# Eight-core recurrent and routed feed-forward layer: GpSimd's sums ahead of the scatter, a fourth staging row, transposes that lead each group, and an early load of the second tile's rows

### What is the reference?

```python
z = layernorm(x)                      # (16, 2048, 1024), eps 1e-5, no weights
# recurrence on z
r = rmsnorm(z) * norm_w
f = max(sigmoid(r @ wf.T), 0.9); v = r @ wi.T; o = sigmoid(r @ wo_attn.T)
h[t] = f * h[t-1] + (1 - f) * outer(v)    # 8 heads of 128 x 128
s = z + o * h.sum(-1)
# routed feed-forward layer on z
e = argmax(z @ W_router)              # one of 4 experts for each row
inter = gelu(z @ W1[e] + b1[e])       # 1024 -> 4096
y = layernorm(inter @ Wo + bo + z) * gamma + beta    # 4096 -> 1024
out = x + s * silu(y)
```

### Which lines change?

GpSimd issues the sums of unit n+2 before the scatter of unit n and the gathers of unit n+3. A fourth staging row is used for chunk 3 alone; the others rotate over three rows. In the slots of chunks 0 to 2 the transposes of the next slot's rows go before the product of the group. The third product of the sort (`do_S(3)`) and its evacuation move behind the first slot's transposes, and the wait for the last of the recurrence too. The first 28 chunks of the second tile's rows load during the last chunk of the first layer.

```diff
-NR = 3
+NR = 4
-PE_AT[62].append(("S", 3))
-SORT_AT = {48: 1, 51: 2, 52: 3, 53: 4, 54: 5, 55: 6, 58: 7, 59: 8, 63: 9}
+SORT_AT = {48: 1, 51: 2, 52: 3, 53: 4, 54: 5, 55: 6, 58: 7, 59: 8, 61: 9}
...
-    st = [place("st%d" % r, [128, ROW], BF16, OFF_ST + 2 * ROW * r) for r in range(NR)]
+    st = [place("st%d" % r, [128, ROW], BF16, OFF_ST + 2 * ROW * r if r < 3 else OFF_LO) for r in range(NR)]
...
+        def row(c):
+            return c if c < NR else (c - 1) % 3
...
                         sy.dma_start(out=it[0][1][:, 0:12 * TT], in_=inter[0, :, 16:28, :]).then_inc(d_it[0][1], 16)
+                        free = g_of(SL - 1, CH - 1, 5)
+                        sy.wait_ge(w_R[free % NWB], nth(free, NWB))
+                        sy.dma_start(out=it[1][0][:, :], in_=inter[1, :, 0:16, :]).then_inc(d_it[1][0], 16)
+                        free = g_of(SL - 1, CH - 1, 7)
+                        sy.wait_ge(w_R[free % NWB], nth(free, NWB))
+                        sy.dma_start(out=it[1][1][:, 0:12 * TT], in_=inter[1, :, 16:28, :]).then_inc(d_it[1][1], 16)
...
-                for t in range(1, NT):
+                sy.dma_start(out=it[1][1][:, 12 * TT:16 * TT], in_=inter[1, :, 28:32, :]).then_inc(d_it[1][1], 16)
+                for t in range(2, NT):
...
                 for n in range(NB):
+                    if n + 2 < NB:
+                        unit(n + 2)
                     scatter(n)
                     if n + 3 < NB:
                         gather_unit(n + 3)
-                    if n + 2 < NB:
-                        unit(n + 2)
...
-                for i in range(3):
-                    last = len(PJ) - 1 - i
-                    te.wait_ge(pj_F[last % 3], nth(last, 3))
-                te.wait_ge(vl_F, len(VL))
...
+                    elif n == 3:
+                        te.wait_ge(vl_F, len(VL))
...
                 for h in range(SB):
                     do_G(0, h)
+                do_S(3)
+                for i in range(3):
+                    last = len(PJ) - 1 - i
+                    te.wait_ge(pj_F[last % 3], nth(last, 3))
                 te.wait_ge(d_w1[0], 128)
                 for j in range(NSLOT):
-                    emptied_tr(TR["G", SB * j + SB - 1, 1])
                     for i in range(max(FC, SB)):
+                        if i < SB and j + 1 < NSLOT:
+                            do_G(j + 1, i)
+                        if i == 0:
+                            emptied_tr(TR["G", SB * j + SB - 1, 1])
                         if i < FC:
                             first(0, i, j)
-                        if i < SB and j + 1 < NSLOT:
-                            do_G(j + 1, i)
```

More of the change, by code:

```diff
@@ L100, in counts @@
                 vl[what] = len(vl)
+    vl["S", 3] = len(vl)
     for b in range(NBK):
@@ L273, in build_core @@
         NG1 = SL * CH * NSLOT
+        def row(c):
+            return c if c < NR else (c - 1) % 3
         def stored(r, rows):
-            return 16 * len(range(r, rows, NR))
+            return 16 * sum(row(c) == r for c in range(rows))
         with nc.Block() as block:
@@ L336, in _ @@
                         out=inter[:, :, c, :].rearrange("t p n -> p t n"),
-                        in_=st[c % NR][:, 0:T].rearrange("p (t n) -> p t n", t=NT),
-                    ).then_inc(d_st[c % NR], 16)
+                        in_=st[row(c)][:, 0:T].rearrange("p (t n) -> p t n", t=NT),
+                    ).then_inc(d_st[row(c)], 16)
                     if c == 20:
@@ L354, in _ @@
                     sy.dma_start(out=dst[:, :], in_=src[:].rearrange("(o d) -> o d", o=1).broadcast_to([128, D])).then_inc(d_rep, 16)
-                for t in range(1, NT):
+                sy.dma_start(out=it[1][1][:, 12 * TT:16 * TT], in_=inter[1, :, 28:32, :]).then_inc(d_it[1][1], 16)
+                for t in range(2, NT):
                     for h in range(2):
-                        if t >= 2:
-                            sy.wait_ge(u_R, 4 * (t - 1))
+                        sy.wait_ge(u_R, 4 * (t - 1))
                         sy.dma_start(out=it[t % 2][h][:, :], in_=inter[t, :, 16 * h:16 * h + 16, :]).then_inc(d_it[t % 2][h], 16)
@@ L734, in _ @@
                         for h in range(2):
-                            te.wait_ge(d_it[t % 2][h], 16 * (t // 2 + 1) + (16 if (t % 2 == 0 and h == 1) else 0))
+                            te.wait_ge(d_it[t % 2][h], 16 * (t // 2 + 1 + h))
                     te.wait_ge(v_uF, u - 3)
@@ L749, in gelu @@
                 if j == 0 and c >= NR:
-                    sc.wait_ge(d_st[c % NR], stored(c % NR, c))
+                    sc.wait_ge(d_st[row(c)], stored(row(c), c))
                 sc.drain()
                 sc.wait_ge(w_R[n % NWB], nth(n, NWB))
-                ins = sc.activation(st[c % NR][:, bass.ds(v, SW)], bank[W1BANKS[n % NWB]][:, 0:SW], AF.Gelu,
+                ins = sc.activation(st[row(c)][:, bass.ds(v, SW)], bank[W1BANKS[n % NWB]][:, 0:SW], AF.Gelu,
                                     bias=b1sel[:, j * IC + c:j * IC + c + 1])
@@ L869, in _ @@
                     for i in range(max(FC, SB)):
+                        if i < SB and j + 1 < NSLOT:
+                            ev_G(j + 1, i, 1)
                         if i < FC:
                             gelu(sc, 0, i, j)
-                        if i < SB and j + 1 < NSLOT:
-                            ev_G(j + 1, i, 1)
                     if j == 0:
@@ L1127, in sort9 @@
                 def sort9():
-                    v.wait_ge(vl_R, VL["S", 3] + 1)
-                    ids(idx_u[:, :], NB)
                     b3 = b1sel[:, :].rearrange("p (j c) -> p j c", j=NSLOT)
@@ L1172, in _ @@
                     do_chunk(n)
+                v.wait_ge(vl_R, VL["S", 3] + 1)
+                ids(idx_u[:, :], NB)
                 for b in range(SB, NBK):
```

### What does the profiler show before the change?

One profiled execution on the slowest core, in us unless ns is written; L12 is line 12 of the kernel. 1 busy time (PEld: TensorE's weight loads), 2 busy tenths in 40 slices (PEclk: granted clock), 3 DMA queues, 4 the chain that ended last, 5 costly groups with the idle time before them and its releaser, 6 DMA issues.

```text
span 1574.2 us, 28458 instructions; the slowest of 8 cores (1562.8 to 1574.2 us)
## 1 busy us (share of the span) xinstructions
PE 1375.8 (87%) x8148; PEld 740.4 (47%) x8148; DVE 532.7 (34%) x867; ACT 652.7 (41%) x1062; POOL 427.9 (27%) x386
## 2 busy tenths in 40 slices
PE   2878888897778499999999999999899999999950
PEld 1434444443455266666666666654344444444420
DVE  1466777778411000000000000000254555555555
ACT  4577788542444144444444444440122222222222
POOL 2001111134542010010101010002265656666654
PEclk9999999998899699999999999999999999999985
DMA  9734334192549693939476875839846546645332
GB/s 167 183 81 107 95 108 135 54 136 53 152 109 100 124 136 90 162 72 152 96 129 106 191 108 108 138 119 190 272 139 209 187 145 221 227 143 190 113 103 80
DMA packets 113255, 213.71 MB, mean 136 GB/s; under 512 B 6360, under 2 KB 80224, under 8 KB 111072
## 3 DMA queue, kind: packets, MB, share of 16 engines
q0 software_dynamic: 59904, 109.60, 37.1%
q1 hardware_dynamic: 53216, 102.31, 21.4%
HBM read 193.02 MB, written 67.11 MB: 165 GB/s over the span
## 4 chain that ended last, share of the span: by engine, by line
PE 50%; DVE 12%; POOL 11%; issue 8%; ACT 7%; DMA 6%; DVEq 5%; ACTq 1%; another core or an unknown queue 0%; POOLq 0%; SPq 0%
PE bank L682 37%; PE bank L591 5%; PE bank L715 4%; POOL xnb L458 4%; DMA xu<-x,idx_u 3%; DVE zv L1223 2%; POOL out L463 2%; DMA inter<-st 2%; DVE s_sb L945 2%; POOL xnu L449 2%; POOL yu L450 2%; ACT junk L772 2%; POOL xu L451 1%; DVE uts L1198 1%; DVE yv L1194 1%
## 5 line engine op out<-in xcount | busy, mean ns | idle before, releaser
L682 PE MATMUL bank<-xT,w 128*128 128x384 bf16 x3584 | 592.5, 327 | 40.2 <-ACT st L753 21.7
L682 PEld LDWEIGHTS bank<-xT,w 128*128 x3584 | 350.6, 98 | 270.4 <-issue 46.3
L753 ACT ACTIVATE st<-bank,b1sel 128x384 f32 x448 | 260.9, 582 | 363.3 <-PE bank L682 334.1
L1194 DVE TENSOR_TENSOR yv<-bank,xnb 128x512 f32<-128x512 f32 x64 | 41.2, 686 | 788.6 <-PE bank L715 622.7
L715 PE MATMUL bank<-wo_sb,itB 128*128 128x512 bf16 x1024 | 228.2, 382 | 6.6 <-DMA wo_sb<-wo 6.6
L715 PE MATMUL bank<-wo_sb,itA 128*128 128x512 bf16 x1024 | 225.9, 379 | 2.7 <-issue 2.3
L715 PEld LDWEIGHTS bank<-wo_sb,itB 128*128 128x128 bf16 x1024 | 100.6, 98 | 129.4 <-issue 10.1
L715 PEld LDWEIGHTS bank<-wo_sb,itA 128*128 128x128 bf16 x1024 | 100.1, 98 | 124.0 <-issue 4.0
L403 POOL DMA_DIRECT2D w<-w x64 | 47.7, 774 | 403.0 <-PE bank L682 380.8
L883 ACT ACT_TABLE_LOAD x32 | 41.1, 1283 | 262.2 <-DVEq L1204 262.2
L388 POOL TENSOR_SCALAR f_sb<-f_sb 128x512 f32<-128x512 f32 x64 | 45.9, 717 | 322.2 <-ACT f_sb L817 322.2
(11 more groups left out here) (166 smaller groups left out, 1114.5 us busy)
## 6 DMA issues: line engine op xcount, KB each, us to landing
w<-w POOLq DMA_DIRECT2D x64, 512.0 KB, 24.4
inter<-st SPq DMA_DIRECT2D x32, 1024.0 KB, 15.7
itA<-inter SPq DMA_DIRECT2D x8, 2048.0 KB, 11.5
itB<-inter SPq DMA_DIRECT2D x7, 2048.0 KB
x_a<-x SPq DMA_DIRECT2D x4, 2048.0 KB, 14.1
xnr<-xn SPq DMA_DIRECT2D x8, 1024.0 KB, 7.4
x_b<-x SPq DMA_DIRECT2D x4, 2048.0 KB, 13.7
ysr<-ytm SPq DMA_DIRECT2D x16, 512.0 KB, 5.8
```

The lines of the kernel that those rows point to most:

```text
L682: ins = te.matmul(bank[W1BANKS[n % NWB]][:, 0:SW], w1k[s % 2][k][:, bass.ds(v, 128)], xT[:, (j * KC + k) * SW:(j * KC + k + 1) * SW], star ...
L753: ins = sc.activation(st[c % NR][:, bass.ds(v, SW)], bank[W1BANKS[n % NWB]][:, 0:SW], AF.Gelu, bias=b1sel[:, j * IC + c:j * IC + c + 1])
L1194: v.tensor_tensor(yv[b][:, half * TT:(half + 1) * TT], bank[2 * (n % 4) + half][:, :], xnb[b][:, half * TT:(half + 1) * TT], OP.add)
```

### How fast was the old version?

| | us |
|---|---|
| median of the runs | 1571.09 |
| the profiled execution's own time | 1576.05 |
| its span, slowest core | 1574.2 |
| spans of the other cores | 1562.8 to 1572.5 |
| TensorE busy | 1375.8 (87%) |
| ScalarE busy | 652.7 (41%) |
| VectorE busy | 532.7 (34%) |
| GpSimd busy | 427.9 (27%) |

### What was predicted before the run?

Bounds: in the first layer the transpose order and one store wait, in the second the loop of GpSimd and VectorE, four units behind TensorE. Sum: 1571 - 42 + 30 = 1559 us, range 1528 to 1588.

### Faster or slower?

Slower: a run takes 2.2% more time than it did.

The changed kernel took 1607.89 us (median, 1607.64 to 1613.76), against 1572.08 us before in the same session: ratio 1.0222, 95% interval 1.019 to 1.0255. It is slower, by about 35 us; whether by more than 2% the interval leaves open. The profiled execution has a span of 1611.9 us on its slowest core, which the table compares with the slowest core of before.

A forecast was written before the change was run, and what follows sets the result against it.

The forecast's parts named there:

- First failed term: First layer: new transpose order, fourth staging row and relieved wo wait were together estimated to gain 42 us.
- Chunk 4 started near 559: First layer, kernel before: chunk 4 was taken to start near 559 us, after the 30.07 us wait.
- And should start near 520 to 525: First layer, changed kernel: chunk 4 was to start near 520 to 525 us, thanks to the fourth row.
- The 6.6 us wait for wo, relieved: TensorE's 6.6 us wait for wo was to be relieved by moving 3.5 MB ahead of it.
- Second failed term: Second layer: GpSimd waiting for every landing was to lose 41 us by the sum, taken as 30 us.
- The price of a short round: Second layer, GpSimd's loop: a round was to take 14.0 us against 13.6 before, 0.4 us more in 28 rounds.
- 8 us each: Second layer: landings beside a 4 MB load, every fourth round, were to cost some 8 us more, six times.
- loads that fall beside the sums cost less: Second layer: the reason given for taking the loss as 30 us instead of the summed 41 us.
- the two deductions of the forecast: Second layer's loss: 7 us off for load cost already paid, 11 us off for the second round's sums coming earlier.
- The lag of four units: Second layer: the kernel's end four units behind TensorE, worth 38 us, was not to be worked off.
- The strongest way to the other side: Whole kernel: every load hits its gather in full and weights hold chunk 4, giving 1595 us; slower had chance 0.07.

### Why was the prediction wrong?

**The main cause.** The change made the kernel slower because GpSimd now runs the sums of a unit directly behind the gathers that bring their inputs, and waits for the landing in each of 29 rounds: 174.4 us of waits, where it had 7.3 us. Most of that took the place of waits for VectorE's result (126.3 us before, 18.2 us after). The loss is in the rounds: from 13.64 us to 13.96 us in 24 of them, and to 25.5 us in the five beside a load of a tile's rows. With GpSimd's old order put back and everything else of the change kept, the kernel took 0.9966 of the time before, against 1.0222 with the new order; the new order alone, put into the kernel before, gave 1.0287. Both say 40 to 45 us for the order of three calls.

**Forecast 1559 us in a range of 1528 to 1588, measured 1607.9.** That the new round makes GpSimd wait for every landing was seen, and that this costs time; the sum failed in two terms. The gain ahead of the second layer's fifth unit was put 31 us too high, the loss behind it 19 us too low.

**First failed term: 42 us gained before the fifth unit of the second layer.** The slowest core's trace has 11 us, and the kernel with GpSimd's old order gained 5 us in all. Three steps went wrong.

- "Chunk 4 started near 559": I counted all 14 groups of chunk 3 after the 30.07 us wait for the store. Six had run before it. In the chain before, 3,200 products follow the wait, which are 400 groups, and chunks 4 to 31 are 392; eight groups of 1.3 us were left, and chunk 4 started near 551.

```profile
540.44 522.23 PE bank L682 x3200
```

- "And should start near 520 to 525": TensorE was there at 519.9 us, 31 us sooner than before, but waited 18.7 us for the second slice of W1 and started at 538.6 us. The transfers had not moved as far. The last piece of the slice was issued at 497.0 us and landed 41 us later; in the kernel before it was issued at 506 us and landed 38.5 us later, at 544.7 us. I had assumed that the end of a busy stretch of the DMA engines moves forward as far as its start does. They were already 73% to 100% busy from 500 to 540 us before, and the slice was there 6 us ahead of its first use. The chain after shows the wait and the start:

```profile
497.00 41.16 DMA w<-w
538.58 512.00 PE bank L688 x3136
```

  With three staging rows in place of four, both with GpSimd's old order, the time was the same (0.9968 against 0.9966 of the kernel before): the fourth row removed a wait of 30 us and gave nothing that can be measured.
- "The 6.6 us wait for wo, relieved": it turned into 9.0 us of waiting for the last piece of the first tile's rows. Without the early load of the second tile the kernel with GpSimd's old order took the same time (0.996). This moved megabytes and no time.

What is left of the gain, 0.3%, must then come from the new order of transposes and sort; that is by exclusion, as this part was not run alone. The traces fit it: with three rows and the new order TensorE left its wait behind the store at 526 to 534 us (cores 0 to 5), against 533 to 541 us before.

**Second failed term: 30 us lost in the second layer.** The loss was 48.6 us from the fifth unit to the end. The price of a short round was right: 14.0 us forecast, and 24 short rounds of 13.96 us on average measured, against 13.64 us before. In its parts there was luck: the issues took 5.5 us and not 5.1, and the landing came 3.9 us on average after the end of the last issue and not 4.6 (I had added 0.8 us for a signal, which no run shows). The long rounds were too cheap. I first took 8 us each and then cut the sum from 41 to 30 us, since "loads that fall beside the sums cost less". None fell so. Each of the five loads was issued between 0.1 us before and 2.7 us behind a scatter, that is 1 to 5 us ahead of that round's last gather, and ran 17.5 to 18.9 us, longer than a whole short round of 14 us. So every one of the five met its gather in full, and the five rounds took 25.5 us on average. With the large loads cut to a sixteenth, which leaves most of the tiles' rows stale, no wait was over 4.4 us and the time was 1551.4 us in one execution: 56 us less for five loads, where 5 x 11.55 us are 58. The sum with these sizes, and with the two deductions of the forecast (7 us for what loads cost before, 11 us for an earlier start of the loop), is 29 x 0.32 + 5 x 11.55 - 7 - 11 = 49 us, against 48.6 us measured. The deductions were near in sum, 18 us: what loads cost before was 11 us, and the start and the end of the loop gave 7 us.

**What was right.** The lag of four units between TensorE and the end of the kernel was not worked off, as forecast: GpSimd's round set the pace before (13.64 us) and sets it after, only by another wait.

**The strongest way to the other side** was put at 1595 us, "every load hits its gather in full and weights still hold chunk 4". This is what happened, 13 us dearer still, and a slower kernel had a chance of only 0.07. Both halves could have been read from the trace before: its chain has gathers that landed after 19.42, 16.58 and 13.78 us beside loads, longer than a round, and the DMA engines were full until 540 us.

The Trainium skill, "DMA: Bandwidth & Descriptors", section "Queues, rings and completion order", says that each DMA engine takes turns, packet by packet, between the queues that have work for it. The traces agree as far as they go: a gather beside a tile load landed after 16.0 to 17.0 us, and after 4.3 to 5.6 us without one. The turns themselves are not shown by any run here.

### What carries over to other kernels?

When an engine issues a transfer and also uses what it brings, look at what stands between the two in its order: moving the use in front of some other work moves it back behind the latest issue, and every landing becomes a wait. Price such a wait with the longest landing beside the large loads that recur, and if a load is longer than a round, count all of them. A removed wait is worth only the distance to the next thing that must arrive; where the DMA engines are busy throughout, work that is ready earlier does not pull the transfers forward.

### What did the runs show of the hardware that was not expected?

Two of VectorE's instructions grew when GpSimd's sums were moved beside them, with the first sum between the scatter and the gathers and the second behind the gathers: `zv` at L1234 from 1.28 to 4.00 us and `yu` at L1241 from 0.69 to 2.33 us; each ended 0.5 to 1.1 us after the sum beside it. VectorE's busy time rose from 532.7 to 642.6 us over the same 867 instructions. Its step to `yv`, which reads one operand from a bank, kept 1.29 us for its two halves even where it ran beside a sum, as before at 1403.0 us. The Trainium skill, "SBUF — State Buffer", section "SBUF: two separate sides", describes this: a VectorE instruction with two inputs in SBUF and a GpSimd instruction that reads SBUF take an exclusive lock, and the later one waits for the whole of the other. The durations agree with it. So does `yv`, with its one input in SBUF. Which one came first can't be told from the trace: it has `zv` starting 0.8 us before the sum that it seems to have waited for.
